# A delta-rule recurrence regrouped: chunks of 64 tokens for pairs of sequences in place of chunks of 128 for one

### What is the reference?

```python
B, T, D, H, K, V, F = (4, 512, 256, 8, 128, 128, 1024)
n = layernorm(x, ln1_w, ln1_b)
q = l2norm(silu(n @ Wq)); k = l2norm(silu(n @ Wk)); v = silu(n @ Wv)
beta = sigmoid(n @ Wb); alpha = sigmoid(n @ Wa)
def step(S, inp):                      # one token, per head
    q_t, k_t, v_t, a_t, b_t = inp
    kS = einsum('bhk,bhkv->bhv', k_t, S)
    bk = (b_t[..., None] * k_t)[..., :, None]
    S = a_t[..., None, None] * (S - bk * kS[..., None, :]) + bk * v_t[..., None, :]
    return S, einsum('bhk,bhkv->bhv', q_t, S)
x = x + scan(step).reshape(b, t, H * V) @ Wo
x = x + gelu(layernorm(x) @ W1 + b1) @ W2 + b2
```

### What does the change do?

The recurrence takes 16 steps, each one chunk of 64 tokens of two sequences (rows or columns 0 to 63 the first, 64 to 127 the second); steps alternate between the two pairs of sequences, so a state is used again two steps later. The tokens are reordered for the first stage by a second copy of the input. The inverse has only the levels 32 and 64 (x32, t32). Key products, key-by-state and query-by-key products have one product for each of the two sequences into 64 of the 128 output partitions; state update and outputs have one for each on 64 of the 128 rows, into a PSUM bank of its own; query-by-state has one for each with the whole 128x128 state as weights. The decays within a chunk are stored by the first stage and loaded by the second, and ScalarE exponentiates the decays by row once. The new values are scaled by their decay to the chunk's end on ScalarE, where GpSimd scaled the keys. The mask of the decays is an affine_select on GpSimd. GpSimd's adding of the mask and weighting of the keys in the recurrence, the products x64 and t64, and their copies are gone. In the diff, most removed lines and the loads, stores and waits that only follow are left out.

```diff
+NSC = 4
+BIAS, KDECAY, GEND0, GEND1 = range(NSC)
+C = P // 2
+STEPS = NT
+PAIRS = B // 2
...
-                pool.wait_ge(gb_loaded[n % DECAYS], 16 * (n // DECAYS + 1))
-                nc.gpsimd.tensor_tensor(decay[n % DECAYS][:], decay[n % DECAYS][:],
-                                        mask_far[:].unsqueeze(1).broadcast_to([P, H, P]), ALU.add).then_inc(far_ready, 1)
-            pool.wait_ge(mask_loaded, 16)
+                pool.wait_ge(gb_loaded[n % DECAYS], 32 * (n // DECAYS + 1))
+                for s in range(2):
+                    mine = decay[n % DECAYS][s * C:(s + 1) * C, :, :]
+                    nc.gpsimd.affine_select(mine, mine, [[0, H], [1, C]], ALU.is_ge, SHUT,
+                                            base=0, channel_multiplier=-1).then_inc(far_ready, 1)
+                    pool.wait_ge(far_ready, 2 * n + s + 1)
...
             def key_products(m):
-                for g in range(NG):
-                    pe.wait_ge(kt_copied, 2 * m + g + 1)
-                    if m:
-                        pe.wait_ge(at_ready, 4 * (m - 1) + 2 * g + 2)
-                    for h in range(GH):
-                        hh = g * GH + h
-                        last = nc.tensor.matmul(kk[g][:, h, :], k_t[m % 2][:, hh, :], k_t[m % 2][:, hh, :],
+                pe.wait_ge(kt_copied, 2 * m + 2)
+                if m >= 2:
+                    pe.wait_ge(at_ready, m - 1)
+                for h in range(H):
+                    for s in range(2):
+                        keys = k_t[m % 2][:, s, h, :]
+                        last = nc.tensor.matmul(kk[m % 2][s * C:(s + 1) * C, h, :], keys, keys,
                                                 start=True, stop=True, skip_group_check=True)
-                    last.then_inc(kk_done, 1)
+                last.then_inc(kk_done, 1)
...
             def kq_products(n):
                 pe.wait_ge(kt_loaded[n % 2], 16 * (n // 2 + 1))
-                for g in range(NG):
-                    pe.wait_ge(qt_copied, 2 * n + g + 1)
-                    if not first(n):
-                        pe.wait_ge(qg_ready, 2 * later(n) + g + 1)
-                    for h in range(GH):
-                        hh = g * GH + h
-                        last = nc.tensor.matmul(qb[g][:, h, :], k_t[n % 2][:, hh, :], q_t[:, hh, :],
+                pe.wait_ge(qt_copied, 2 * n + 2)
+                for h in range(H):
+                    for s in range(2):
+                        last = nc.tensor.matmul(kq[ROWS[s], h, :], k_t[n % 2][:, s, h, :], q_t[:, s, h, :],
                                                 start=True, stop=True, skip_group_check=True)
-                    last.then_inc(kq_done, 1)
-            def x32(n):
-                pe.wait_ge(at_loaded[n % 2], 48 * (n // 2 + 1))
-                pe.wait_ge(low_loaded[n % 2], 48 * (n // 2 + 1))
-                if n:
-                    pe.wait_ge(lt32_ready, 3 * n)
-                else:
-                    pe.wait_ge(l32_zero, 1)
-                for h in range(H):
-                    nc.tensor.matmul(l32[Q1, h, :], a01[n % 2][Q0, h, :], ltop[n % 2][Q0, h, Q0],
-                                     start=True, stop=True, skip_group_check=True)
-                    last = nc.tensor.matmul(l32[Q3, h, :], a23[n % 2][Q2, h, :], ltop[n % 2][Q2, h, Q0],
-                                            start=True, stop=True, skip_group_check=True)
-                last.then_inc(x32_done, 1)
+                last.then_inc(kq_done, 1)
...
             def t32(n):
                 pe.wait_ge(y32_ready, n + 1)
                 pe.wait_ge(tri_loaded[n % 2], 16 * NB * (n // 2 + 1))
                 diag = tinv_t[n % 2]
                 for h in range(H):
...
+                    nc.tensor.matmul(t32_out[Q2, h, :], y32[Q3, h, :], diag[Q3, h, Q3],
                                      start=True, stop=True, skip_group_check=True)
...
+                    last = nc.tensor.matmul(t32_out[Q0, h, :], y32[Q1, h, :], diag[Q1, h, Q1],
                                             start=True, stop=True, skip_group_check=True)
                 last.then_inc(t32_done, 1)
...
             def k_state(n):
...
+                pe.wait_ge(kg_ready, with_state(n + 1))
                 for g in range(NG):
...
+                    pe.wait_ge(s_ready, 4 * (n - PAIRS) + 2 * g + 2)
+                    pe.wait_ge(yk_ready, GH * (2 * (n - 1) + g + 1))
                     for h in range(GH):
                         hh = g * GH + h
...
+                        for s in range(2):
+                            last = nc.tensor.matmul(upd[g][ROWS[s], h, :], kg_t[:, s, hh, :], state[n % 2][:, s, hh, :],
+                                                    start=True, stop=True, skip_group_check=True)
                     last.then_inc(ks_done, 1)
...
+            def q_state(n):
+                pe.wait_ge(qg_ready, 2 * with_state(n + 1))
+                output_free(n)
+                for h in range(H):
+                    for s in range(2):
+                        nc.tensor.matmul(ob[s][:, h, :], state[n % 2][:, s, h, :], qg_t[n % 2][:, s, h, :],
+                                         start=(h == 0), stop=False, skip_group_check=True)
+            def output_free(n):
                 if n:
...
+                    pe.wait_ge(o_copied, 2 * n)
+                if placed(n):
+                    pe.wait_ge(x1_ready, placed(n))
+            def new_state(n, g):
+                if g == 0:
+                    pe.wait_ge(k_loaded[n % 2], 16 * (n // 2 + 1))
+                pe.wait_ge(yk_ready, GH * (2 * n + g + 1))
+                if 2 * n + g:
+                    pe.wait_ge(s_ready, 2 * (2 * n + g))
+                for h in range(GH):
+                    hh = g * GH + h
+                    for s in range(2):
+                        last = nc.tensor.matmul(new[s][:, h, :], k_in[n % 2][ROWS[s], hh, :], yk[ROWS[s], hh, :],
                                                 start=True, stop=True, skip_group_check=True)
...
+                last.then_inc(kw_done, 1)
             def outputs(n):
...
+                pe.wait_ge(attn_ready, n + 1)
+                pe.wait_ge(y_copied, 2 * n + 2)
+                if begins(n):
+                    output_free(n)
+                for h in range(H):
+                    for s in range(2):
+                        last = nc.tensor.matmul(ob[s][:, h, :], y[ROWS[s], h, :], attn_t[n % 2][ROWS[s], h, :],
+                                                start=(begins(n) and h == 0), stop=(h == H - 1), skip_group_check=True)
+                last.then_inc(o_done, 1)
...
             q_transposes(0)
             x32(0)
             kq_products(0)
             t32(0)
-            x64(0)
-            for n in range(NT):
-                more = n + 1 < NT
-                if not first(n):
-                    k_state(n)
-                t64(n)
+            for n in range(STEPS):
+                more = n + 1 < STEPS
+                solve_rhs(n)
+                project(n)
                 if more:
                     q_transposes(n + 1)
-                if n:
-                    project(n - 1)
-                solve_rhs(n)
+                if not begins(n):
+                    q_state(n)
+                if not ends(n):
+                    new_state(n, 0)
                 if more:
                     x32(n + 1)
                     kq_products(n + 1)
-                if not first(n):
-                    q_state(n)
-                if not final(n):
-                    new_state(n)
+                outputs(n)
                 if more:
                     t32(n + 1)
-                outputs(n)
-                if more:
-                    x64(n + 1)
-            project(NT - 1)
+                if more and not begins(n + 1):
+                    k_state(n + 1)
+                if not ends(n):
+                    new_state(n, 1)
+            project(STEPS)
...
             def y_copies(n):
                 for g in range(NG):
                     if n:
-                        act.wait_ge(o_done, 2 * (n - 1) + g + 1)
+                        act.wait_ge(o_done, n)
                     act.wait_ge(y_done, 2 * n + g + 1)
                     copy(y[:, heads(g), :], upd[g][:], y_copied)
+                    if n:
+                        act.wait_ge(kw_done, min(2 * (n - 1) + g + 1, 2 * LAST))
+                    for h in range(GH):
+                        hh = g * GH + h
+                        nc.scalar.activation(yk[:, hh, :], upd[g][:, h, :], ACT.Copy,
+                                             scale=scalars[:, n, KDECAY, hh:hh + 1]).then_inc(yk_ready, 1)
...
             def q_decayed(n):
+                dve.wait_ge(eg_loaded[n % 2], 32 * (n // 2 + 1))
+                if with_state(n - 1):
+                    dve.wait_ge(o_done, n - 1)
                 for g in range(NG):
...
                     dve.wait_ge(qt_copied, 2 * n + g + 1)
...
```

(216 more changed lines are left out.)

407 lines of the change are left out of this document (170 added, 237 removed).

### What does the profiler show before the change?

One profiled execution on the slowest core, in us unless ns is written; L12 is line 12 of the kernel. 1 busy time (PEld: TensorE's weight loads), 2 busy tenths in 40 slices (PEclk: granted clock), 3 DMA queues, 4 the chain that ended last, 5 costly groups with the idle time before them and its releaser, 6 DMA issues. The chain is left out here.

```text
span 1173.0 us, 19182 instructions
## 1 busy us (share of the span) xinstructions
PE 1006.6 (86%) x6743; PEld 794.7 (68%) x6744; DVE 618.5 (53%) x1498; ACT 460.0 (39%) x1007; POOL 379.9 (32%) x253
## 2 busy tenths in 40 slices
PE   5999889784499999999989998698696608999996
PEld 5555545453499999999979997677575505667664
DVE  4233795596178687735422222166877322555554
ACT  4677565453254545545424443144142101212210
POOL 1377457554342533615300001340411050112112
PEclk9999899898599999999989999799897658999998
DMA  5256656556896746556100000950000470101000
GB/s 186 81 222 211 209 165 238 167 190 202 257 285 199 232 140 187 165 172 202 31 1 2 1 1 1 363 173 7 0 0 1 138 257 25 31 29 34 29 29 1
DMA packets 109267, 142.60 MB, mean 122 GB/s; under 512 B 61441, under 2 KB 85252, under 8 KB 107014
## 3 DMA queue, kind: packets, MB, share of 16 engines
q1 hardware_dynamic: 107318, 137.35, 37.0%
q0 software_dynamic: 1872, 4.22, 1.0%
HBM read 91.22 MB, written 51.22 MB: 121 GB/s over the span
## 5 line engine op out<-in xcount | busy, mean ns | idle before, releaser
L513 PE MATMUL pj_p<-pj_w_qkv,pj_n_t 128*128 128x512 f32 x384 | 175.5, 608 | 1.2 <-ACT pj_act L472 1.2
L513 PEld LDWEIGHTS pj_p<-pj_w_qkv,pj_n_t 128*128 128x128 f32 x384 | 73.1, 197 | 82.0 <-issue 78.8
L472 ACT ACTIVATE pj_act<-pj_p 128x512 f32<-128x512 f32 x96 | 54.9, 594 | 87.3 <-PE pj_p L513 87.2
L1959 PE MATMUL ex_h_ps<-expert_w,ex_x_t 128*128 x184 | 86.0, 612 | 1.6 <-issue 1.0
L1978 PE MATMUL ex_y_ps<-ex_w,ex_h_t 128*128 x368 | 85.0, 385 | 2.2 <-DVE ex_h_t L2134 2.2
L1978 PEld LDWEIGHTS ex_y_ps<-ex_w,ex_h_t 128*128 128x128 f32 x368 | 69.4, 193 | 11.7 <-issue 2.9
L416 POOL TENSOR_TENSOR pj_rn<-pj_rn,pj_half 128x16 f32<-128x16 f32 x16 | 46.9, 2929 | 87.1 <-DVE pj_rn L383 86.9
L2134 DVE TENSOR_SCALAR ex_h_t<-ex_ht,ex_b_now 128x128 f32<-128x128 f32 x184 | 49.7, 343 | 35.0 <-PE ex_ht L1970 32.1
L1205 PEld LDWEIGHTS ff_f<-ff_h_t,ffn_W 128*128 128x128 f32 x512 | 62.2, 199 | 2.1 <-ACT ff_h_t L1231 1.3
L1241 ACT ACTIVATE ff_g_t<-ff_f,ffn_b 128x128 f32<-128x128 f32 x128 | 36.6, 368 | 68.0 <-PE ff_f L1205 68.0
L1205 PE MATMUL ff_f<-ff_h_t,ffn_W 128*128 128x128 f32 x512 | 62.4, 282 | 0.9 <-ACT ff_h_t L1231 0.9
(11 more groups left out here) (283 smaller groups left out, 2209.7 us busy)
## 6 DMA issues: line engine op xcount, KB each, us to landing
qkv_dram<-pj_act SPq DMA_DIRECT2D x16, 1536.0 KB, 7.7
pj_decay<-grow_dram SPq DMA_DIRECT2D x16, 512.0 KB, 4.7
kt_dram<-pj_k_t SPq DMA_DIRECT2D x16, 512.0 KB, 6.0
dl_q_in<-qkv_dram SPq DMA_DIRECT2D x16, 512.0 KB, 4.2
dl_gb<-grow_dram SPq DMA_DIRECT2D x16, 512.0 KB, 5.2
dl_k_t<-kt_dram SPq DMA_DIRECT2D x16, 512.0 KB, 6.8
dl_v_in<-qkv_dram SPq DMA_DIRECT2D x16, 512.0 KB, 4.1
expert_w<-in_ffn_W SPq DMA_DIRECT2D x8, 1024.0 KB, 12.2
```

The source lines that it names most:

```text
L472: nc.scalar.activation(act[:, n % SLOTS, j * 512:(j + 1) * 512], proj[(6 * n + c) % 4][:], ACT.Silu).then_inc(act_ready, 1)
L513: last = nc.tensor.matmul(proj[(6 * n + c) % 4][:], n_t[:, n, k, :], w_qkv[:, k, j * 512:(j + 1) * 512], start=(k == 0), stop=(k == KD - 1))
L1959: last = nc.tensor.matmul(ps_h[i][:], x_t[:, k, :], w1[:, ds(e, 1), k, i * 512:(i + 1) * 512].rearrange("p o f -> p (o f)"), start=(k == 0 ...
```

### How fast was the old version?

| | |
|---|---|
| time before, median of 3 runs | 1166.77 us (1165.5 to 1167.25) |
| the profiled execution's own time | 1174.81 us |
| its span in the profile | 1173.0 us |
| TensorE busy | 1006.6 us (86%) |
| VectorE busy | 618.5 us (53%) |
| ScalarE busy | 460.0 us (39%) |
| GpSimd busy | 379.9 us (32%) |

### What happened to the run time?

Slower: a run takes 2.9% more time than it did.

The kernel takes 1200.97 us (median; 1195.34 to 1202.71) after the change and 1166.69 us before: a ratio of 1.0288, 95% interval 1.0256 to 1.032. It is slower by 34 us, where 1144 us (1118 to 1190) was forecast.

What follows compares the result with a forecast made beforehand. The prediction took TensorE to bound the recurrence. It summed -15 us there and -8 us in the projections to -23 us, from 1166.69 us before to 1144 us, range 1118 to 1190, with chance 0.69 of faster.

Steps and rivals of the forecast that it cites:

- TensorE is the bound, so its products are counted and the other engines taken as nothing: In the recurrence TensorE, busy 59.32 of 60 us, sets the time; savings on GpSimd and ScalarE count as nothing.
- The halves run side by side: In the recurrence, two 64-token products per head overlap on the array at no extra cost; three forms stay near 1.95 to 2.05 us.
- The feared case: In the recurrence, state update and output halves sharing columns don't overlap: +58 us, ending near 1202 us; chance of slower 0.27.
- Query-by-state doubles to 3.9 us, query-by-key falls to 1.14: In the recurrence, full weight blocks loaded twice as often raise query-by-state from 1.95 us; query-by-key falls to the 64-wide price.
- the forecast's terms for such a step: Per recurrence step: 2.28, 0.91 and 0.2 us saved on TensorE, against query-by-state rising from 1.95 to about 3.9 us.
- Net -15 us in the recurrence: Sixteen steps save 54 us; query-by-state adds 31, key-by-state and state update add 8.
- -8 us in the projections: Key products lose nearly half, some 0.9 us a tile; with TensorE waiting for VectorE, only 8 of 14 us are gained.

### Why was the prediction wrong?

The forecast was 1144 us, faster; it came out at 1201. The main cause is the order of VectorE's work in the recurrence. The new kernel runs a piece of the block solver ahead of the residual and the decayed queries, which release TensorE's query-by-state and x32 products. TensorE then waits 31.9 us for these two, and after the waits it runs at 1.2 GHz (mean granted clock 0.77 from 320 to 490 us). With that one piece moved behind both, and nothing else, the kernel took 1143.3 us: the waits fell to 2.9 us, the clock over the same stretch to 0.99, and the slowdown of 2.9% became a gain of 2.3%.

Point by point:

- **"TensorE is the bound, so its products are counted and the other engines taken as nothing": this step failed.** It was read from the kernel before, where TensorE was busy 59.3 of 60 us. There VectorE did first what TensorE needed next. The change moved those operations behind the solver, and VectorE set the pace, though it was no busier (33.9 us between 420 and 480 us, against 52.3 before). The full diff showed the new order, though not the excerpt printed above; the prediction did not follow it. When the first solver piece was put ahead in the old kernel, that kernel slowed too, by 0.8%. And with the solver left in its place, but each of its operations cut to one element, the new kernel still took 1166.4 us (one run) and waited 12.5 us: a wait for a transfer (6.0 us) and operations held up beside GpSimd stood there too.
- **The price of a wait was left out.** A wait of 3.76 us was followed by 20 us at a granted clock of 0.50; query-by-state took 7.06 us there and 3.7 at full clock. With the order moved the recurrence won back 53 us: the same products took TensorE 27 us less, at the higher clock, and it stood still for 26 us less.
- **"The halves run side by side": right.** 32 instructions of key-by-state took 1.97 us, about as long as 16 of the full form before (2.05). The Trainium skill's page "TensorEngine Tiling (Array Packing)", section "Tiling Modes", says that separate tiles can load weights and multiply in parallel; the trace agrees, for halves by columns (1.97 us) and by rows (16 instructions of the state update in 1.16 us, against 1.95 for 16 of the full form). The feared case, that halves sharing columns do not overlap, did not come; that its 1202 us is close to the measured time is an accident.
- **"Query-by-state doubles to 3.9 us, query-by-key falls to 1.14": right,** 3.7 and 1.15 us. A step with state and one projected tile takes 18.2 us at full clock, between transposes at 525.00 and 543.18 us, and took 19.2 before: 1.0 us less, where the forecast's terms for such a step give 1.4.
- **"Net -15 us in the recurrence": the sum missed the ends.** Even with VectorE's order moved, the recurrence is 8 us longer than before, not 15 shorter. From the solve of step 2 to that of the last step the two are level (236.6 and 235.8 us), for the cheaper steps all carry a state, where one tile in four before did not. The start is 10 us shorter; in it the DMA engines are full (share 1.01 from 270 to 310 us) and the granted clock is 0.67, and what each of these costs was not tried. The end is 18 us longer: all four sequences finish in the last two steps, so that four tiles are projected behind the last solve, where it was one, and partly at half clock (0.52 from 562 to 572 us).
- **"-8 us in the projections": far too small; it was -35.** The forecast took 14 us for the halved key products and let waits for VectorE's key copies eat 6 of them. Measured, the key products' busy time fell by 20.6 us (39.9 to 19.3), and the waits in front of them did not eat this up but shrank as well (26.4 to 15.7 us). Together that is as much as the 31 us by which the last key products came earlier; the other 4 of the 35 lie behind them. Three parts were put back one at a time: the solver's old schedule there delayed the last key products by 9.8 us, the key products done twice by 8.3, the decay multiplication done twice by 5.6. Some 7 of the 31 us are not assigned to a cause.

That the kernel with the order moved ended within 1 us of the forecast is an accident: the first stage gained 27 us more than forecast, and the recurrence came out about 23 us worse.

### What carries over to other kernels?

When a change rearranges several engines, follow each in-order engine through one step and ask what stands ahead of the operation that the busiest engine needs next; a filler task belongs behind that operation, with its own waits for transfers and its own slow neighbours counted. A busiest engine at 99% shows that the order was good, not that it will stay so. And a short wait of TensorE should be priced with the time at half clock that follows it, here about as much again.

### What did the runs show of the hardware that was not expected?

With each solver operation cut to a single element per partition, such a VectorE operation took 1.82 to 1.90 us while a GpSimd operation on SBUF ran, and 0.16 us without; in the full solver of the new kernel some took 1.95 to 2.4 us, against about 0.4. Two operations that decay queries from PSUM kept their 1.29 us with GpSimd at work beside them (in the new kernel at 409.78 us, GpSimd busy from 410.41). The Trainium skill's page "GPSIMD Engine Reference", section "1. Specifications", has the SBUF interfaces shared with VectorE, with contention for VectorE instructions with two SBUF inputs; the trace agrees, and the delay lasted until GpSimd's operation had ended.

TensorE's clock stayed at its lower level (1.2 GHz, granted 0.50) for some 20 us of products after one wait (461 to 480 us), much longer than the 3.76 us wait itself. After a wait of 2.57 us it stayed there about as long (354 to 375 us), after one of 4.86 us for some 10 us (409 to 419 us).
